# Cross-attention encoder on one core: values' bias moved from TensorE to VectorE in layers 1 and 2, and one ScalarE conversion moved behind an exponential

## Chip, cores and metric

One core of a Trainium2 chip runs the whole batch of 64. The metric is the device time of one execution in microseconds (us); three runs of the kernel before have 2658.95, 2658.97 and 2659.08, median 2658.97.

## What is computed

For each of the 64 batches (x: 256 x 256, context: 77 x 256), cut to what matters:

```
attn = softmax(x @ ctx^T);  ti = attn @ ctx
enc  = tanh([x, ti] @ W + b) + x                      # the align stage
k = v = ctx                                           # layer 0; later layers: k = v = enc
for i in 0..2:
    Q, K, V = relu(enc @ Wq[i] + bq[i]), relu(k @ Wk[i] + bk[i]), relu(v @ Wv[i] + bv[i])
    out = softmax(mask(Qh Kh^T / 8)) * query_mask @ Vh          # 4 heads of 64
    enc = gamma * (out + enc - mean) / (std + 1e-8) + beta
    enc = leaky_relu(enc @ Wff[i] + bff[i]) + enc
    k = v = enc
```

## The kernel before

A unit is one layer of one batch. Three batches are in work at a time, chains a, b and c; a round is their 3 x 3 units, and a batch left over goes through the last rounds as a fourth chain. The engines' programs are written out by hand, each with semaphore waits of its own, and all walk through the same list of steps: `run_steps` builds a *period* for each unit from an `early` and a `late` part, and a step name that an engine doesn't know is skipped. In a period three units are in work: `project` (its natural layout, queries, keys, mask row), `attend` (the unit before: scores, maxes, exponentials, values, turning the probabilities, mix, back) and `feed` (two before: normalization, feed-forward, encode). In the first periods of a round the align stage of later batches (`opening`, `closing`) comes in between. Rounds 1 to 17 run in a hardware loop, the others are unrolled; TensorE's loop turns between `early` and `late` (its back edge lies between queries and the turns), the other engines' loops between periods.

Products in the f32r type are made of three matmuls of high and low parts (`three`, L535). A tensor's high part is a ScalarE copy (enc_hi, `encode`, L811), the low part POOL's difference of tensor and high part (enc_lo, L942), each in two halves m = 0, 1. The steps that matter here:

- TensorE: `values` (L654) adds x Wv in the PSUM bank BANK_V, by a block of 128 keys, and then as a last matmul (L665) the bias: a matrix of ones times bv_split, whose rows 0 and 32 hold the high and low part of bv. `queries` (L619) waits for both low halves, `norm` (L735) for z, `mix` (L703) for v and for four turned probabilities, two of them copied by VectorE (L1054) and two by ScalarE (L860); `back` (L719) waits for att_t.
- ScalarE: `encode`, `exps` (four exponentials for each half of the queries, L851), `natural_out`, `values_out` (L838, relu and mask from PSUM to v), two turned probabilities, `norm_out` (ln_t), `keys_out`, `row_out`, `mix_out` (att_t), `feed_out` (ff).
- VectorE: `maxes` (L1048), `spread` and `center` (statistics and z), `queries_out` (L1027), two turned probabilities (L1054), `norm_parts` (ln_hi, ln_lo), `row_out`, `blend` (res, L1083), `leak` (L1126).
- POOL: kt, enc_t (L938), enc_lo, the square root (L929).

The bias matmul is this line, for every layer:

```python
mm = pe.matmul(out, ones_r[:, 0:n], bv_split[:, u.l, :], start=False, stop=True)
```

Of the kernel before, what the change touches and what calls it, by code (L numbers as in the profile page):

```python
# [17 lines left out]
P = 128  # L18
# [12 lines left out]
class Unit:  # L31
# [4 lines left out]

    it: object
# [8 lines left out]
    projected: object  # L46


def build_program(nc, x_t, ctx_t, ctx_n, w_align, w_qkvf, columns, bv_row, identity, out_t):
# [14 lines left out]
    with ExitStack() as ctx:  # L64
# [25 lines left out]
        bv_split = sb("bv_split", [P, LAYERS, D], F32R)  # L90

# [40 lines left out]
        kt_raw = sb("kt_raw", [P, DT, S])  # L132

# [50 lines left out]
        bias_rd = sem("bias_rd")  # L184
        pad_rd = sem("pad_rd")
# [10 lines left out]
        th_rd, x0_rd, x0hi_rd, x0lo_rd = (sem(s) for s in ("th_rd", "x0_rd", "x0hi_rd", "x0lo_rd"))  # L196

# [18 lines left out]
        def unit(it, l, c):  # L216


            if not isinstance(it, int):
                n = it * PER_ROUND + (l * CHAINS + c)  # L220
                return Unit(it, c, l, n, it * PER_ROUND + (l * CHAINS + c - CHAINS), it * CHAINS + c, it + 1, it * CHAINS + c,
                            it * (CHAINS * (LAYERS - 1)) + (l * CHAINS + c + 1),
                            it * PER_ROUND + (1 if c == 2 else c + 2 - PER_ROUND))
            if it < 0 or it >= ROUNDS:
                return None
            fourth = c == FOURTH
            if it < JOINT:
                n = it * PER_ROUND + (l * CHAINS + c)
                encoded = it * CHAINS * (LAYERS - 1) + (l * CHAINS + c + 1)
            else:  # L230
                n = JOINT * PER_ROUND + joint.index((it, l, c))
                encoded = JOINT * CHAINS * (LAYERS - 1) + sum(1 for i in joint[:n + 1 - JOINT * PER_ROUND] if i[1] < LAYERS - 1)
# [15 lines left out]
            return Unit(it, c, l, n, before, b, 1 if fourth else it + 1, batches - 1 if fourth else it * CHAINS + c, encoded, projected)  # L248
# [32 lines left out]
        def run_steps(fori, do, turns_amid=False):  # L281
# [6 lines left out]
            def period(it, l, c):  # L288
# [27 lines left out]
                project, attend, feed, coming = at(0), at(1), at(2), at(-1)  # L316
# [11 lines left out]
                def early():  # L328
# [13 lines left out]
                    else:  # L342
# [13 lines left out]
                def late():  # L356
# [56 lines left out]
                    step("encode", feed)  # L413
                    step("align_scores", opening)
# [119 lines left out]
        def _(pe):  # L534
# [107 lines left out]
            def row(u):  # L642

                pe.wait_ge(v_rd, u.n)
# [9 lines left out]
            def values(u, b):  # L654
# [112 lines left out]
            pe.wait_ge(bias_rd, 3)  # L767
            pe.wait_ge(w_split, 2)
# [12 lines left out]
        def _(act):  # L781
# [56 lines left out]
            def values_out(u):  # L838
                act.wait_ge(keepv_rd, u.n + 1)
                act.wait_ge(v_mm, u.n + 1)  # L840
                for b, (t, n) in enumerate(key_blocks(u.l)):
                    ins = act.activation(v[u.c][0:n, b, :, 0:DH], bank2(BANK_V)[0:n, b, :].rearrange("p (h d) -> p h d", h=HEADS),
                                         ACT.Relu, scale=keep_v[0:n, b:b + 1])
                ins.then_inc(v_rd, 1)

            def exps(u, s):
                n = T_CTX if u.l == 0 else S
                for j in range(HEADS):
                    if j % 2 == 0:
# [3 lines left out]
                if s == ST - 1:  # L853
                    act.activation(none_exp[:], nmax[:], ACT.Exp).then_inc(nexp_rd, 1)

# [19 lines left out]
            def feed_out(u):  # L875
                act.wait_ge(enc_rd, u.n * DT)
                for m in range(DT):
# [4 lines left out]
                         encode_first=encode_first, encode=encode, natural_out=natural_out, keys_out=keys_out,  # L882
                         row_out=row_out, values_out=values_out, mix_out=mix_out, norm_out=norm_out, feed_out=feed_out)

            def do(name, u):
                if name.startswith("exps_"):
# [9 lines left out]
            act.wait_ge(const_rd, 4)  # L896
            run_steps(loop_of(act), do)
# [53 lines left out]
        def _(dve):  # L951
# [151 lines left out]

            def center(u):
# [18 lines left out]
            def leak(u):  # L1123
                for m in range(DT):
                    dve.wait_ge(u_rd, u.n * DT + (m + 1))
                    dve.scalar_tensor_tensor(ff[:, m, :], ff[:, m, :], LEAK, ff[:, m, :], ALU.mult, ALU.max).then_inc(ffl_rd, 1)  # L1126
                    if hurried(u):
# [5 lines left out]
                         weights=weights, blend_0=blend_0, blend_1=blend_1, spread=spread, center=center, norm_parts=norm_parts, leak=leak)  # L1133
# [42 lines left out]
```

## Time and profile before

| | |
|---|---|
| median of three runs | 2658.97 us |
| the profiled execution, its own time | 2659.93 us |
| its span (first to last instruction) | 2657.8 us |
| TensorE, busy | 2620.8 us, 99% |
| TensorE, loading weights (beside the matmuls) | 2289.1 us, 86% |
| VectorE (DVE), busy | 2276.0 us, 86% |
| ScalarE (ACT), busy | 2044.3 us, 77% |
| GpSimd (POOL), busy | 1070.1 us, 40% |

Busy time counts an instruction from start to end, and neighbours overlap: what one takes of an engine is the distance of the starts. A number in brackets at the end of a timeline row is the idle time of the engine before it, with what ended it.

### The profile page before, as it was taken

What the parts mean: (1) busy time and instruction counts of PE and PEld (TensorE: products, weight loads), DVE (VectorE), ACT (ScalarE), POOL (GpSimd) and SP (SyncE); (2) the same over time, 40 slices, a digit from 0 to 9 for tenths busy, and PEclk for the clock granted to TensorE, in tenths of its full rate; (3) what the DMA queues carried; (4) which work ended last, traced back from release to release, by engine and by line L of the source; (5) the groups of instructions that cost most, each with busy time, mean ns of one, the idle gap of its engine ahead of it and who ended that gap; (6) DMA issues with size and microseconds to landing.
All of it is one profiled execution on the core that took longest, in us unless ns stands there. A gap on an engine that the chain in (4) does not pass through costs nothing.

```text
span 2657.8 us, 72125 instructions
## 1 busy us (share of the span) xinstructions
PE 2620.8 (99%) x21760; PEld 2289.1 (86%) x21760; DVE 2276.0 (86%) x8457; ACT 2044.3 (77%) x7617; POOL 1070.1 (40%) x1498
## 2 busy tenths in 40 slices
PE   7999999999999999999999999999999999999998
PEld 6888888888888888888888888888888888888886
DVE  6888888888888888888888888888888888888887
ACT  4777777777777777777777777777777777777776
POOL 3343434343443434343434434343434344344332
PEclk9999999999999999999999999999999999999999
DMA  3010100000000101000000001010100000000000
GB/s 99 8 33 2 33 6 29 16 18 17 18 27 8 33 1 33 6 29 10 25 17 18 27 8 33 2 33 3 32 6 29 16 18 27 8 20 14 14 2 17
DMA packets 62526, 52.72 MB, mean 20 GB/s; under 512 B 20450, under 2 KB 62114, under 8 KB 62116
## 3 DMA queue, kind: packets, MB, share of 16 engines
q1 hardware_dynamic: 62116, 47.69, 5.9%
q8 instruction: 205, 3.36, 0.5%
q14 instruction: 205, 1.68, 0.2%
HBM read 30.89 MB, written 16.78 MB: 18 GB/s over the span
## 4 chain that ended last, share of the span: by engine, by line
PE 90%; ACT 4%; DVE 3%; issue 2%; POOL 1%; DMA 0%; SPq 0%; ACTq 0%; DVEq 0%; POOLq 0%
PE ps L536 15%; PE ps L538 12%; PE ps L537 12%; PE ps L681 11%; PE ps L715 10%; PE ps L700 10%; PE ps L722 4%; PE ps L741 3%; PE ps L616 3%; PE ps L604 2%; PE ps L636 2%; PE ps L560 2%; ACT prob L851 2%; PE ps L665 1%; DVE res L1083 1%
## 5 line engine op out<-in xcount | busy, mean ns | idle before, releaser
L851 ACT ACTIVATE prob<-ps,nmax 128x256 f32<-128x256 f32 (+1 forms) x1536 | 625.8, 430 | 43.6 <-DVE nmax L1048 43.6
L1048 DVE TENSOR_REDUCE nmax<-ps 128x2 f32<-128x512 f32 (+1 forms) x768 | 397.7, 559 | 20.4 <-PE ps L681 17.6
L851 ACT ACTIVATION_READ_ACCUMULATOR prob<-ps,nmax 128x1 f32 x1536 | 326.7, 213 | 0.0
L700 PE MATMUL ps<-ident,prob 128*128 128x128 f32 (+1 forms) x2560 | 312.8, 273 | 5.1 <-ACT prob L851 4.8
L879 ACT ACTIVATE ff<-ps,cols 128x256 f32<-128x256 f32 x384 | 181.9, 474 | 146.0 <-PE ps L538 139.7
L700 PEld LDWEIGHTS ps<-ident,prob 128*128 128x128 f32 (+1 forms) x2560 | 284.6, 142 | 9.3 <-ACT prob L851 7.6
L536 PE MATMUL ps<-ln_hi,w_hi 128*128 128x256 f32 x768 | 250.0, 326 | 2.4 <-DVE ln_lo L1121 2.4
L538 PE MATMUL ps<-ln_hi,w_lo 128*128 128x256 f32 x768 | 215.5, 281 | 0.0
L537 PE MATMUL ps<-ln_lo,w_hi 128*128 128x256 f32 x768 | 215.5, 281 | 0.0
L866 ACT ACTIVATE ln_t<-ps,cols 128x256 f32<-128x256 f32 x384 | 208.5, 634 | 4.6 <-PE ps L741 4.6
L1054 DVE COPY prob_t<-ps 128x512 f32<-128x512 f32 (+1 forms) x384 | 211.2, 590 | 0.0
L925 POOL TENSOR_TENSOR kt_a<-kt_raw,keep_row 128x256 f32<-128x256 f32 (+1 forms) x126 | 76.8, 630 | 325.1 <-ACT keep_row L836 323.2
L925 POOL TENSOR_TENSOR kt_c<-kt_raw,keep_row 128x256 f32<-128x256 f32 (+1 forms) x126 | 76.2, 626 | 309.2 <-ACT keep_row L836 309.2
L925 POOL TENSOR_TENSOR kt_b<-kt_raw,keep_row 128x256 f32<-128x256 f32 (+1 forms) x126 | 81.2, 666 | 290.3 <-ACT keep_row L836 290.3
L1126 DVE SCALAR_TENSOR_TENSOR ff<-ff 128x256 f32<-128x256 f32 x384 | 162.2, 450 | 35.6 <-ACT ff L879 35.6
L873 ACT ACTIVATE att_t<-ps 128x256 f32<-128x256 f32 x384 | 154.4, 418 | 47.6 <-PE ps L715 46.9
L860 ACT ACTIVATE prob_t<-ps 128x512 f32<-128x512 f32 (+1 forms) x384 | 190.8, 581 | 0.1
L1118 DVE CAST ln_hi<-ln_t 128x256 fp32r<-128x256 f32 x384 | 109.2, 298 | 82.5 <-ACT ln_t L866 71.0
L829 ACT ACTIVATE kt_raw<-ps,bk_scaled 128x256 f32<-128x256 f32 (+1 forms) x384 | 153.0, 484 | 12.7 <-PE ps L538 9.1
L929 POOL TENSOR_TENSOR std<-var,half 128x2 f32<-128x2 f32 x192 | 134.2, 699 | 68.7 <-DVE var L1062 68.7
L1058 DVE BATCH_NORM_STATS2 bn<-res 128x6 f32<-128x256 f32 x384 | 159.8, 416 | 2.2 <-issue 2.2
L804 ACT ACTIVATE th<-ps,cols 128x256 f32<-128x256 f32 x128 | 60.7, 474 | 128.9 <-PE ps L604 128.9
(316 smaller groups left out, 9186.9 us busy)
## 6 DMA issues: line engine op xcount, KB each, us to landing
out_t<-final SPq DMA_DIRECT2D x64, 256.0 KB, 2.2
xt_a<-in_x_t SPq DMA_DIRECT2D x21, 256.0 KB
xt_b<-in_x_t SPq DMA_DIRECT2D x21, 256.0 KB
xt_c<-in_x_t SPq DMA_DIRECT2D x21, 256.0 KB
prob_t<-in_w_qkvf SPq DMA_DIRECT2D x6, 512.0 KB, 4.2
ct_a<-in_ctx_t SPq DMA_DIRECT2D x21, 77.0 KB
cn_a<-in_ctx_n SPq DMA_DIRECT2D x21, 77.0 KB
ct_b<-in_ctx_t SPq DMA_DIRECT2D x21, 77.0 KB
```

Source lines behind the costliest of these rows:

```text
L536: pe.matmul(out, a_hi, b_hi, start=first, stop=False)
L537: pe.matmul(out, a_hi, b_lo, start=False, stop=False)
L538: return pe.matmul(out, a_lo, b_hi, start=False, stop=last)
L681: mm = pe.matmul(bank2(2 * s + j // 2)[:, j % 2, 0:n], qt[u.c][rows, h // 2, s * P:(s + 1) * P], kt[u.c][rows, h // 2, 0:n], start=True, s ...
L700: mm = pe.transpose(bank2(j)[0:n, b, s * P:(s + 1) * P], prob[:, s, j, t:t + n], ident[:])
L715: mm = pe.matmul(ps[rows, BANK_MIX + m, 0:S], v[u.c][0:n, b, h, :], prob_t[0:n, j, b, :], start=b == 0, stop=b == len(blocks) - 1)
L851: act.activation(prob[:, s, j, 0:n], bank2(2 * s + j // 2)[:, j % 2, 0:n], ACT.Exp, bias=nmax[:, s, j:j + 1], accum_out=p_sum[:, s, j:j + ...
L860: act.activation(prob_t[0:n, j, 0:nb, :], bank2(j)[0:n, 0:nb, :], ACT.Copy).then_inc(pta_rd, 1)
L866: act.activation(ln_t[:, m, :], bank2(BANK_ZT)[:, m, :], ACT.Identity, bias=col(COL_BETA, u.l, m), scale=col(COL_GAMMA, u.l, m)).then_inc( ...
L925: pool.tensor_tensor(kt[u.c][:, m, 0:n], kt_raw[:, m, 0:n], keep_row[:, 0:n], ALU.mult).then_inc(kt_rd, 1)
L1048: dve.tensor_reduce(nmax[:, s, 2 * pair:2 * pair + 2], bank2(2 * s + pair)[:, :, 0:n], AX.X, ALU.max, negate=True).then_inc(max_rd, 1)
L1054: dve.tensor_copy(prob_t[0:n, j, 0:nb, :], bank2(j)[0:n, 0:nb, :]).then_inc(ptd_rd, 1)
```

## The change

In layers 1 and 2 `values` ends with the last of the three-matmul products; the ones-times-bias matmul stays in layer 0. Ahead of the loops TensorE makes two such matmuls once and ScalarE copies the result, both biases in all 128 partitions, to bv_rows. A new VectorE step `values_bias`, behind `maxes_1`, adds bv_rows to BANK_V and writes v_raw in SBUF, and `values_out` of the later layers reads v_raw and waits for it. `exps_0` of the later layers is split in the first exponential and the three others, and the second half of `encode` stands between the two, a period later than before; where the next period attends layer 0 it stays where it was.

```diff
                         step("spread", feed)
                         step("scores_1", attend)
-                        step("exps_0", attend)
+                        step("exp_first", attend)
+                        step("encode_second", fed)
+                        step("exps_others", attend)
                         step("values_1", attend)
                         step("maxes_1", attend)
+                        step("values_bias", attend)
                         step("center", feed)
...
                     step("encode", feed)
+                    step("encode_first_half", feed)
+                    if project is None or project.l == 0:
+                        step("encode_second", feed)
...
                 for k in range(DT):
-                    three(out, a_hi[u.c][:, k, t:t + n], a_lo[u.c][:, k, t:t + n], w_hi[:, u.l, 2, k, :], w_lo[:, u.l, 2, k, :],
-                          k == 0, False)
-                mm = pe.matmul(out, ones_r[:, 0:n], bv_split[:, u.l, :], start=False, stop=True)
+                    mm = three(out, a_hi[u.c][:, k, t:t + n], a_lo[u.c][:, k, t:t + n], w_hi[:, u.l, 2, k, :], w_lo[:, u.l, 2, k, :],
+                               k == 0, k == DT - 1 and u.l > 0)
+                if u.l == 0:
+                    mm = pe.matmul(out, ones_r[:, 0:n], bv_split[:, u.l, :], start=False, stop=True)
...
+            for l in range(1, LAYERS):
+                mm = pe.matmul(ps[:, BANK_V, (l - 1) * D:l * D], ones_r[:], bv_split[:, l, :], start=True, stop=True)
+            mm.then_inc(bv_mm, 1)
...
-            def encode(u):
+            def encode(u, m):
                 if u.l == LAYERS - 1:
                     return
-                for m in range(DT):
-                    act.wait_ge(enc_rd, u.n * DT + (m + 1))
-                    act.activation(enc_hi[u.c][:, m, :], enc_t[u.c][:, m, :], ACT.Copy).then_inc(enchi_rd, 1)
+                act.wait_ge(enc_rd, u.n * DT + (m + 1))
+                act.activation(enc_hi[u.c][:, m, :], enc_t[u.c][:, m, :], ACT.Copy).then_inc(enchi_rd, 1)
...
             def values_out(u):
                 act.wait_ge(keepv_rd, u.n + 1)
-                act.wait_ge(v_mm, u.n + 1)
+                if u.l == 0:
+                    act.wait_ge(v_mm, u.n + 1)
+                else:
+                    act.wait_ge(vraw_rd, u.later)
+                source = bank2(BANK_V) if u.l == 0 else v_raw
...
+            act.wait_ge(bv_mm, 1)
+            act.activation(bv_rows[:].rearrange("p l d -> p (l d)"), ps[:, BANK_V, 0:(LAYERS - 1) * D], ACT.Copy).then_inc(bvrows_rd, 1)
...
+            def values_bias(u):
+                dve.wait_ge(v_mm, u.n + 1)
+                dve.wait_ge(v_rd, u.n)
+                dve.wait_ge(bvrows_rd, 1)
+                dve.tensor_tensor(v_raw[:], bank2(BANK_V), bv_rows[:, u.l - 1].unsqueeze(1).broadcast_to([P, ST, D]), ALU.add
+                                  ).then_inc(vraw_rd, 1)
```

How ScalarE's program stands before, in the loop, from feed_out of the last period that attends layer 0 into the next one, with the exponentials of chain a's layer 1 (ISA and REGISTER_ALU rows are the sequencer's own, for waits):

```order
L879 ACTIVATE ff<-ps,cols 128x256 x2
L816 ACTIVATE enc_hi_b<-enc_t_b 128x256 x2
L850 ISA
L851 ACTIVATE prob,p_sum<-ps,nmax 128x256 x2
L850 REGISTER_ALU
L851 ACTIVATE prob,p_sum<-ps,nmax 128x256 x2
L850 REGISTER_ALU
L851 ACTIVATE prob,p_sum<-ps,nmax 128x256 x2
L850 REGISTER_ALU
L851 ACTIVATE prob,p_sum<-ps,nmax 128x256 x2
```

And after the change:

```order
L921 ACTIVATE ff<-ps,cols 128x256 x2
L842 ACTIVATE enc_hi_b<-enc_t_b 128x256
L886 ISA
L887 ACTIVATE prob,p_sum<-ps,nmax 128x256
L842 ACTIVATE enc_hi_b<-enc_t_b 128x256
L887 ACTIVATE prob,p_sum<-ps,nmax 128x256
L886 REGISTER_ALU
L887 ACTIVATE prob,p_sum<-ps,nmax 128x256 x2
L886 REGISTER_ALU
L887 ACTIVATE prob,p_sum<-ps,nmax 128x256 x2
L886 REGISTER_ALU
L887 ACTIVATE prob,p_sum<-ps,nmax 128x256 x2
```

The second enc_hi_b has moved over the first exponential.

VectorE before, in the loop, in the period behind a round's last unit: from the second pair of maxes over z to the first instruction on the context of a batch to come. Behind it come the other four of these, then qt_a (two instructions) and the two copies prob_t, before and after the change alike:

```order
L1048 TENSOR_REDUCE nmax<-ps 128x2
L1047 REGISTER_ALU
L1048 TENSOR_REDUCE nmax<-ps 128x2
L1106 TENSOR_SCALAR std_eps<-std 128x2
L1108 RECIPROCAL rstd<-std_eps 128x2
L1112 TENSOR_SCALAR z<-res,mv,rstd 128x256 x2
L997 ISA
L998 CAST ct_hi_c<-ct_c 128x2x77
```

And after the change:

```order
L1092 TENSOR_REDUCE nmax<-ps 128x2
L1091 REGISTER_ALU
L1092 TENSOR_REDUCE nmax<-ps 128x2
L1149 REGISTER_ALU
L1153 TENSOR_TENSOR v_raw<-ps,bv_rows 128x512
L1158 TENSOR_SCALAR std_eps<-std 128x2
L1160 RECIPROCAL rstd<-std_eps 128x2
L1164 TENSOR_SCALAR z<-res,mv,rstd 128x256 x2
L1041 ISA
L1042 CAST ct_hi_c<-ct_c 128x2x77
```

v_raw stands behind the last max, and z and all that follows behind it.

## Rows read from the trace of the kernel before

**Rows 1.** The page: busy time of the engines; the chain that ended last.
```profile
PE 2620.8 (99%) x21760; PEld 2289.1 (86%) x21760; DVE 2276.0 (86%) x8457; ACT 2044.3 (77%) x7617; POOL 1070.1 (40%) x1498
...
PE 90%; ACT 4%; DVE 3%; issue 2%; POOL 1%; DMA 0%; SPq 0%; ACTq 0%; DVEq 0%; POOLq 0%
```

**Rows 2.** Groups by form, TensorE: line, tiles, count | busy us, mean ns | idle before.
```profile
L665 PE MATMUL ps<-bv_split,ones_r 128*128 128x256 f32 x256 | 71.5, 279 | 0.0
```

**Rows 3.** Timeline, TensorE, query matmuls: start us, us, what.
```profile
1303.42 0.28 PE L537 MATMUL ps<-enc_lo_b,w_hi 128*128 128x256 f32 x1
...
1304.72 1.91 PE L700 MATMUL ps<-ident,prob 128*128 128x128 f32 x16
```

**Rows 4.** Timeline, TensorE, a middle period and the next one's start.
```profile
1312.43 1.14 PE L681 MATMUL ps<-kt_b,qt_b 64*128 64x256 f32 x8
...
1316.85 0.36 PE L536 MATMUL ps<-enc_hi_c,w_hi 128*128 128x256 f32 x1
...
1318.36 1.91 PE L700 MATMUL ps<-ident,prob 128*128 128x128 f32 x16
...
1324.06 0.44 PE L722 MATMUL ps<-ident,att_t 128*128 128x128 f32 x2
...
1326.05 1.14 PE L681 MATMUL ps<-kt_c,qt_c 64*128 64x256 f32 x8
```

**Rows 5.** Timeline, ScalarE, the same period; in brackets the idle time before.
```profile
1314.31 0.42 ACT L816 ACTIVATE enc_hi_c<-enc_t_c 128x256 fp32r<-128x256 f32 x1 [1.30 <-POOL enc_t_c L938]
...
1314.99 0.42 ACT L816 ACTIVATE enc_hi_c<-enc_t_c 128x256 fp32r<-128x256 f32 x1 [0.27 <-POOL enc_t_c L938]
1315.32 0.46 ACT L851 ACTIVATE prob<-ps,nmax 128x256 f32<-128x256 f32 x1
...
1317.11 0.48 ACT L851 ACTIVATE prob<-ps,nmax 128x256 f32<-128x256 f32 x1
...
1317.56 0.49 ACT L851 ACTIVATE prob<-ps,nmax 128x256 f32<-128x256 f32 x1
...
1323.35 0.51 ACT L873 ACTIVATE att_t<-ps 128x256 f32<-128x256 f32 x1
```

**Rows 6.** Timeline, POOL, the same period.
```profile
1314.93 1.42 POOL L943 TENSOR_TENSOR enc_lo_c<-enc_t_c,enc_hi_c 128x256 fp32r<-128x256 f32 x2
```

**Rows 7.** Timeline, VectorE, the same period.
```profile
1318.56 0.88 DVE L1027 TENSOR_SCALAR qt_c<-ps,cols 128x256 f32<-128x256 f32 x2 [0.38 <-PE ps L538]
...
1322.14 0.68 DVE L1118 CAST ln_hi<-ln_t 128x256 fp32r<-128x256 f32 x2 [0.80 <-ACT ln_t L866]
```

**Rows 8.** Groups by form, VectorE: a max from PSUM, a two-input subtraction.
```profile
L1048 DVE TENSOR_REDUCE nmax<-ps 128x2 f32<-128x512 f32 x512 | 328.6, 683 | 3.6 <-issue 2.9 <-PE ps L681 0.7
...
L1121 DVE TENSOR_TENSOR ln_lo<-ln_t,ln_hi 128x256 fp32r<-128x256 f32 x384 | 150.4, 433 | 0.0
```

**Rows 9.** Timeline, VectorE, period behind a round's last unit; the copies of another round.
```profile
1246.22 1.29 DVE L1048 TENSOR_REDUCE nmax<-ps 128x2 f32<-128x512 f32 x2 [0.17 <-issue]
...
1252.27 1.27 DVE L1054 COPY prob_t<-ps 128x512 f32<-128x512 f32 x2
...
1256.27 1.79 DVE L1083 SCALAR_TENSOR_TENSOR res<-ps,rscale,enc_n_c 128x64 f32<-128x64 f32 x8 [0.16 <-PE ps L722]
...
1741.38 1.27 DVE L1054 COPY prob_t<-ps 128x512 f32<-128x512 f32 x2
```

**Rows 10.** Timeline, TensorE, the same two periods.
```profile
1253.91 1.95 PE L715 MATMUL ps<-prob_t,v_c 128*64 128x256 f32 x16
1255.79 0.44 PE L722 MATMUL ps<-ident,att_t 128*128 128x128 f32 x2
...
1743.53 1.30 PE L715 MATMUL ps<-prob_t,v_c 128*64 128x256 f32 x10
```

**Rows 11.** Busy times by stretch: us, five engines, then PEclk, DMA share, GB/s.
```profile
2647.00:2657.00 10.00, 3.85 (x16) 3.12 (x16) 2.82 (x8) 1.97 (x4) 1.44 (x2) 0.54 0.13 46
1200.00:1322.00 122.00, 121.90 (x1021) 106.79 (x1020) 105.87 (x395) 95.46 (x358) 50.15 (x70) 1.00 0.06 19
```

More of the change, by code:

```diff
@@ L46 @@
     projected: object
+    later: object
 def build_program(nc, x_t, ctx_t, ctx_n, w_align, w_qkvf, columns, bv_row, identity, out_t):
@@ L132, in build_program @@
         kt_raw = sb("kt_raw", [P, DT, S])
+        v_raw = sb("v_raw", [P, ST, D])
         nmax = sb("nmax", [P, ST, HEADS])
@@ L229, in unit @@
                 encoded = it * CHAINS * (LAYERS - 1) + (l * CHAINS + c + 1)
+                later = it * CHAINS * (LAYERS - 1) + ((l - 1) * CHAINS + c + 1)
             else:
                 n = JOINT * PER_ROUND + joint.index((it, l, c))
-                encoded = JOINT * CHAINS * (LAYERS - 1) + sum(1 for i in joint[:n + 1 - JOINT * PER_ROUND] if i[1] < LAYERS - 1)
+                so_far = joint[:n + 1 - JOINT * PER_ROUND]
+                encoded = JOINT * CHAINS * (LAYERS - 1) + sum(1 for i in so_far if i[1] < LAYERS - 1)
+                later = JOINT * CHAINS * (LAYERS - 1) + sum(1 for i in so_far if i[1] > 0)
             if l == 0:
@@ L247, in unit @@
             projected = None if it == 0 and c < 2 else unit_number(*opened) + 1
-            return Unit(it, c, l, n, before, b, 1 if fourth else it + 1, batches - 1 if fourth else it * CHAINS + c, encoded, projected)
+            return Unit(it, c, l, n, before, b, 1 if fourth else it + 1, batches - 1 if fourth else it * CHAINS + c, encoded, projected, later)
         def unit_number(it, l, c):
@@ L314, in opened_at @@
                     return unit(it + 1, 0, k - 1) if k in (1, 2) else None
-                project, attend, feed, coming = at(0), at(1), at(2), at(-1)
+                project, attend, feed, fed, coming = at(0), at(1), at(2), at(3), at(-1)
                 if coming is not None and coming.l > 0:
@@ L642, in row @@
             def row(u):
-                pe.wait_ge(v_rd, u.n)
+                if in_first_round(u) and u.n == 0:
+                    pe.wait_ge(bvrows_rd, 1)
+                else:
+                    pe.wait_ge(v_rd, u.n)
                 if u.l == 0:
@@ L839, in values_out, with exps @@
                 act.wait_ge(keepv_rd, u.n + 1)
-                act.wait_ge(v_mm, u.n + 1)
+                if u.l == 0:
+                    act.wait_ge(v_mm, u.n + 1)
+                else:
+                    act.wait_ge(vraw_rd, u.later)
+                source = bank2(BANK_V) if u.l == 0 else v_raw
                 for b, (t, n) in enumerate(key_blocks(u.l)):
-                    ins = act.activation(v[u.c][0:n, b, :, 0:DH], bank2(BANK_V)[0:n, b, :].rearrange("p (h d) -> p h d", h=HEADS),
+                    ins = act.activation(v[u.c][0:n, b, :, 0:DH], source[0:n, b, :].rearrange("p (h d) -> p h d", h=HEADS),
                                          ACT.Relu, scale=keep_v[0:n, b:b + 1])
                 ins.then_inc(v_rd, 1)
-            def exps(u, s):
+            def exps(u, s, slots=range(HEADS)):
                 n = T_CTX if u.l == 0 else S
-                for j in range(HEADS):
-                    if j % 2 == 0:
+                for j in slots:
+                    if j % 2 == 0 or j == slots[0]:
                         act.wait_ge(max_rd, u.n * (2 * ST) + (2 * s + j // 2 + 1))
@@ L854, in exps, with exp_first, exps_others @@
                     act.activation(none_exp[:], nmax[:], ACT.Exp).then_inc(nexp_rd, 1)
+            def exp_first(u):
+                exps(u, 0, [0])
+            def exps_others(u):
+                exps(u, 0, range(1, HEADS))
             def turn(u, j):
@@ L1132, in _ @@
                          align_rest_then=align_rest_then, start=start, keep=keep, queries_out=queries_out, row_out=row_out,
-                         weights=weights, blend_0=blend_0, blend_1=blend_1, spread=spread, center=center, norm_parts=norm_parts, leak=leak)
+                         weights=weights, blend_0=blend_0, blend_1=blend_1, values_bias=values_bias, spread=spread, center=center, norm_parts=norm_parts, leak=leak)
             def do(name, u):
```

15 lines of the change are left out of this document (12 added, 3 removed).

## The prediction

> **What bounds the kernel now.** I read the page's busy shares and the chain that ended last first [rows 1]: TensorE is busy 99% of the span and is 90% of the chain. Its waits are short and few, so a matmul that goes is time saved, unless the engines that feed TensorE can't keep the faster pace. The groups by form give the bias matmuls of layers 1 and 2, 256 of them [rows 2]; their 279 ns is a latency. What one takes from its neighbours is the spacing of starts: in the run of query matmuls, of the same shape, eleven spacings take 1304.72 - 1303.42 = 1.30 us, 0.118 us each [rows 3]. Then I read one middle period, four engines side by side, for how late each input of TensorE comes [rows 4 to 7], and last the one period of a round in which VectorE has no idle time [rows 9, 10].
>
> **The middle period.** From scores to scores it lasts 1326.05 - 1312.43 = 13.63 us [rows 4]. ScalarE waits 1.30 and 0.27 us for the two halves of enc_t (POOL's sums), then works without a gap until att_t at 1323.35, which ends at 1323.86; TensorE takes it (back_0) at 1324.06 [rows 4, 5]. So that input is 0.20 us early, and it is the tightest one. The fifth exponential starts at 1317.11 and the sixth at 1317.56, and TensorE's turn of the fifth starts at 1318.36: 0.8 us behind the fact that ScalarE is on to the next [rows 4, 5]. The low parts that queries needs end at 1314.93 + 1.42 = 1316.35, the queries start at 1316.85: 0.50 us [rows 4, 6]. VectorE waits 0.38 us for TensorE's queries and 0.80 us for ln_t [rows 7].
>
> **The removed matmuls.** 2 in each of the 128 later-layer units: 256 x 0.118 = 30.2 us, 0.236 us a unit, all of it on the path where TensorE runs without a gap. Layer 0 keeps its own. The Trainium skill, "TensorE: Matmul & The Clock Gate", Back-to-back issue gap, gives 262 cycles for 256 columns, 0.109 us at 2.4 GHz: by it the term would be 27.9 us and the forecast 2.3 us higher. The trace shows 0.118 [rows 3], and the trace's number is used.
>
> **The added VectorE instruction.** values_bias reads 512 columns of PSUM. The 512-column max from PSUM takes 683 ns [rows 8], the 512-column copy 1.27 us for two [rows 9]: 0.60 us from one start to the next. A second input can't make it cheaper than these, so 0.60 is the lower end. The upper end is twice the 256-column two-input subtraction, 2 x 0.433 = 0.87 [rows 8]. I take 0.60, since the reads from PSUM of the same size agree on it.
> - In a middle period it stands ahead of center, queries_out and the turn's copies. 0.38 us of it goes into the wait for queries, the rest into the 0.80 us before ln_hi [rows 7]: 1.18 us of idle time cover even 0.87. z, now done before VectorE's idle time begins at 1318.18, comes 0.6 us later, by about 1318.8; the norm transposes that read it stand behind the 16 turns, which last until about 1320.1 [rows 4]. I cost it at nothing there; without that cover it would be 0.60 a period.
> - In the period that follows the last unit of a round (layer 2 of chain c attended, layer 0 of chain a projected) nothing covers it. From its first max at 1246.22 VectorE has no idle time until 1256.1, where it waits 0.16 us for TensorE's back_0 [rows 9]. The two prob_t copies end at 1252.27 + 1.27 = 1253.54, and mix, which needs both, starts at 1253.91: 0.37 us later [rows 9, 10]. I looked at all 20 such places: 0.34 to 0.89 us, 0.57 in the mean; the two shown are 0.37 and 1743.53 - 1742.65 = 0.88. The spread is TensorE's: there is a gap of changing length at its loop's back edge, between queries and turn. After the change the copies end 0.60 later, and TensorE would be there 0.236 earlier. With 0.05 for the hand-over (VectorE's res starts at 1256.27, 0.04 behind back_0's end at 1256.23 [rows 9, 10]) TensorE waits 0.60 + 0.236 + 0.05 - 0.57 = 0.32 us in the mean, 20 times: **+6.4 us**. What is late next is blend, where VectorE waits for TensorE again, so VectorE's delay goes no further than TensorE's. At 0.87 us for the add it would be 20 x 0.59 = 12 us.
>
> **Values' way out.** values_out now waits for VectorE instead of TensorE, and all of ScalarE's late part is queued behind that wait. v_raw would be there by about 1317.7, and ScalarE comes to it after eight exponentials and natural_out, about 2 us behind the fifth exponential's 1317.11 [rows 5]; the read from SBUF instead of PSUM changes 0.1 us at most. Nothing. In the one last unit, without queries to fill the time, the add is on the path: +0.4, between 0 and 0.6.
>
> **The moved high part.** The second half of enc_t's high part now stands behind the first exponential, in 5 periods of a round. ScalarE used to wait 0.27 us for the sum; now the exponential (0.45 from start to start [rows 5]) fills that wait, and the half follows with its input there. Before: half, wait, half, exponential: 1314.31 to about 1315.77 for the second exponential. After: half at 1314.31, exponential 0.33 behind it (as 1315.32 behind 1314.99), half 0.45 later, next exponential at 1315.42, 0.35 us earlier. This is a gain of slack, not of time: att_t's 0.20 us, which alone is less than the 0.236 by which TensorE gets faster, becomes 0.20 + 0.35 - 0.236 = 0.31. The price is on POOL's queue: its second subtraction waits for this half, and spread's pow stands behind it. The half would end at about 1315.5, POOL's first subtraction ends at 1314.93 + 1.42 / 2 = 1315.64 [rows 6]: no delay, and queries' 0.50 shrink by the 0.236 only. In the first later-layer period of a round the exponential must wait for VectorE's max, and the half comes about 0.3 us later there; queries has room for that too.
>
> **Program start.** Two matmuls and one ScalarE copy of 512 columns come before the loops. TensorE's first work waits for VectorE's split until 9.1 us anyway. Between -0.5 and +1; I take 0.
>
> **The sum** against the profiled execution's 2659.93 us (span 2657.8): -30.2 + 6.4 + 0.4 = -23.4. The median of the runs is 2658.97, 0.96 below the profiled one, so 2635.6.
>
> **Rivals.**
> - *All of it (12%).* The single VectorE-bound period absorbs the add, because VectorE gets ahead there with ScalarE: -30, **2629**. Against it: VectorE's blend just before waits for TensorE, so it can't get ahead.
> - *ScalarE paces (15%).* The move frees little of the 0.35 us, because the first exponential waits for its max everywhere. Then back_0 comes late: 0.236 - (0.20 - 0.05) = 0.09 us in each of the 108 other later-layer periods, 9.7 us: **2645**.
> - *No gain (5%).* The loop leak, POOL's sum, high part, exponentials, ln_t, VectorE's parts, blend, leak is the true pace at 13.6 us, and TensorE merely fits it. Then only its waits grow: within 5 us of **2659**. For it: 0.20 us is little. Against it: ScalarE's waits on TensorE in the same loop.
> - *Slower: the add lands on the path (5%).* VectorE's idle 1.18 us turns out to be the shadow of its own lateness, each later input moves with it, and every later-layer unit pays 0.60 - 0.236: 128 x 0.364 = +46.6, **2705**. It decides once the add takes more than the idle time that does not move along. Against it: the ln_t wait is set by ScalarE, whose queue isn't delayed by the add.
> - *Slower: the clock (1%).* New waits 20 times over could let TensorE's clock drop: the granted clock is 0.54 in the stretch behind the idle time at the program's end, against 1.00 in the middle [rows 11]. If each let TensorE run at about half its pace for the rest of a period, some 9 us, it would be 20 times that on top of the forecast: 2816. The middle's own gaps of up to 0.5 us at the loop's edge come with 1.00, so waits of 0.3 should too. The Trainium skill, the same page, A second HAM failure mode: psum-queue depth-cycling, says that frequent short idle gaps between groups of matmuls let the clock swing; this is that rival.
> - *That it does not do what it says*: the 256 matmuls are gone by the code, so I give that nothing of its own.
>
> **Chances.** Forecast 61%, own range 2631 to 2641 (add at 0.60 to 0.87, start and end). A difference under 0.2%, 5.3 us, can't be told from none. Faster: 61 + 12 + 15 and 1 for a mixture = 89%; same 5%; slower 6%. The range takes in the full gain and the ScalarE-paced case, 2628 to 2647.
>
> **What would show it.** Right: L665's group 256 fewer; middle periods of 13.39 us; a TensorE wait in front of mix on VectorE's copy, 20 times, 0 to 0.55 us each, 6 us in all; VectorE's wait before ln_hi shrunk to about 0.3 us and the one for queries gone; ScalarE's second wait for enc_t gone. Wrong: waits on att_t or ln_lo of many periods (ScalarE paces), a middle period of over 13.5 us, v_raw of over 0.9 us, or waits on enc_lo in front of queries.

## The result, and the profile after

The changed kernel takes 2638.72 us (median of 4 runs, 2637.48 to 2639.83), beside 2659.02 for the kernel before in the same session (2658.95 to 2659.36): a ratio of 0.9923, 95% interval 0.9911 to 0.9934, or 20.3 us less. The forecast was 2635.6 with 2628 to 2647. The profiled execution took 2639.03 us, its span is 2637.2, which is 20.6 less than before.

The page after the change, busy time of the engines and the chain that ended last (before: [rows 1]):

```profile
PE 2594.2 (98%) x21506; PEld 2263.4 (86%) x21506; DVE 2339.1 (89%) x8585; ACT 2043.0 (77%) x7618; POOL 1075.0 (41%) x1498
...
PE 81%; DVE 9%; ACT 6%; issue 2%; POOL 1%; DVEq 0%; DMA 0%; SPq 0%; POOLq 0%; ACTq 0%
```

TensorE has 254 matmuls fewer (256 gone, 2 new ones ahead of the loops). It still makes up most of the chain, but VectorE's share has grown from 3% to 9%. Where that is shows in the waits of TensorE (us in total, times, longest), which had no such line before:

```profile
PE ps L739 <- DVE prob_t L1098: 9.0, 20, 0.5
```

These are 19 of the 20 periods behind a round's last unit and the very last unit of the program. One of them looks like this in TensorE's timeline (the mix that started at 1253.91 without a wait in [rows 10]):

```profile
1244.93 1.95 PE L739 MATMUL ps<-prob_t,v_c 128*64 128x256 f32 x16 [0.47 <-DVE prob_t L1098]
```

A middle period after the change, TensorE (before: [rows 4]):

```profile
1316.59 1.14 PE L705 MATMUL ps<-kt_c,qt_c 64*128 64x256 f32 x8
...
1320.79 0.36 PE L556 MATMUL ps<-enc_hi_a,w_hi 128*128 128x256 f32 x1
...
1322.29 1.91 PE L724 MATMUL ps<-ident,prob 128*128 128x128 f32 x16
...
1327.99 0.44 PE L746 MATMUL ps<-ident,att_t 128*128 128x128 f32 x2
...
1330.00 1.14 PE L705 MATMUL ps<-kt_a,qt_a 64*128 64x256 f32 x8
```

From scores to scores it is 1330.00 - 1316.59 = 13.41 us, where it was 13.63. The same period on ScalarE (before: [rows 5]):

```profile
1318.47 0.42 ACT L842 ACTIVATE enc_hi_a<-enc_t_a 128x256 fp32r<-128x256 f32 x1 [1.29 <-POOL enc_t_a L982]
1318.79 0.46 ACT L887 ACTIVATE prob<-ps,nmax 128x256 f32<-128x256 f32 x1
...
1319.24 0.40 ACT L842 ACTIVATE enc_hi_a<-enc_t_a 128x256 fp32r<-128x256 f32 x1
1319.55 0.46 ACT L887 ACTIVATE prob<-ps,nmax 128x256 f32<-128x256 f32 x1
...
1325.25 1.08 ACT L908 ACTIVATE ln_t<-ps,cols 128x256 f32<-128x256 f32 x2
...
1327.26 0.44 ACT L915 ACTIVATE att_t<-ps 128x256 f32<-128x256 f32 x1
```

The 0.27 us wait for the second half is gone, and the second exponential starts 1.08 us behind the first high part; before it was 1315.32 + 0.45 - 1314.31 = 1.46 [rows 5]. The move frees 0.38 us. On VectorE (before: [rows 7]) the new addition stands ahead of the rest, the wait for queries is gone, and the one ahead of ln_hi has shrunk from 0.80 to 0.41:

```profile
1321.15 0.68 DVE L1153 TENSOR_TENSOR v_raw<-ps,bv_rows 128x512 f32<-128x512 f32 x1
1321.75 0.16 DVE L1158 TENSOR_SCALAR std_eps<-std 128x2 f32<-128x2 f32 x1
...
1322.79 0.87 DVE L1071 TENSOR_SCALAR qt_a<-ps,cols 128x256 f32<-128x256 f32 x2
...
1325.98 0.68 DVE L1170 CAST ln_hi<-ln_t 128x256 fp32r<-128x256 f32 x2 [0.41 <-ACT ln_t L908]
```

To see where the 20.6 us come from I took, in both timelines, the time from one mix to the next, by the unit whose mix ends it, over 16 rounds of the loop (means, us):

| mix of | before | after | bias alone | move alone | align_split later | two adds |
|---|---|---|---|---|---|---|
| layer 1, chain a | 15.55 | 15.32 | 15.32 | 15.57 | 15.32 | 15.38 |
| layer 1, chain b | 13.63 | 13.41 | 13.42 | 13.63 | 13.41 | 13.39 |
| layer 1, chain c | 13.63 | 13.41 | 13.61 | 13.64 | 13.40 | 13.42 |
| layer 2, chain a | 13.62 | 13.41 | 13.66 | 13.62 | 13.41 | 13.40 |
| layer 2, chain b | 13.64 | 13.41 | 13.65 | 13.64 | 13.40 | 13.42 |
| layer 2, chain c (last) | 13.14 | 13.27 | 14.11 | 12.96 | 12.75 | 13.87 |
| the next round's first | 11.60 | 11.60 | 11.61 | 11.62 | 11.87 | 11.67 |

The other layer-0 mixes are the same within 0.03. So the change saves 0.225 us in a period that is not behind a last unit (107 of them, -23.9 in all; one saves only 0.04). It pays 0.13 in one that is, in the loop, and +2.2 over all 20 such places. The very last unit takes 11.52 instead of 11.04 (+0.48). That is -21.2.

The rest is no clear price or gain of the change. The first mix starts at 45.41 instead of 44.85 (+0.56); but in the ten kernels below whose program start is the same, it starts anywhere from 43.64 to 45.21. Three single periods of the unrolled part behind the loop differ by -1.81, +0.90 and +1.66, +0.75 in all; 1.3 of the 1.81 is one stop of TensorE in the trace before that the trace after lacks. What follows the last mix is 0.69 us shorter. What makes these differences, that stop apart, stays open. With them the sum is -20.6.

### The profile page after: what moved, and what is told of

It reads as the page before. It is cut to its first block, busy times and chain, and to the rows that moved or that the text cites. A ratio compares the mean times of both kernels' runs of the same rounds, so it can differ in the third digit from the quotient of the medians.

```text
span 2637.2 us, 71873 instructions
## 1 busy us (share of the span) xinstructions
PE 2594.2 (98%) x21506; PEld 2263.4 (86%) x21506; DVE 2339.1 (89%) x8585; ACT 2043.0 (77%) x7618; POOL 1075.0 (41%) x1498
## 4 chain that ended last, share of the span: by engine, by line
PE 81%; DVE 9%; ACT 6%; issue 2%; POOL 1%; DVEq 0%; DMA 0%; SPq 0%; POOLq 0%; ACTq 0%
PE ps L556 13%; PE ps L558 12%; PE ps L557 12%; PE ps L739 10%; PE ps L705 10%; PE ps L724 8%; PE ps L746 4%; PE ps L765 3%; PE ps L636 3%; PE ps L624 2%; ACT prob L887 2%; PE ps L580 2%; DVE res L1127 2%; PE ps L656 2%; DVE nmax L1092 1%
## 5 line engine op out<-in xcount | busy, mean ns | idle before, releaser
L1173 DVE TENSOR_TENSOR ln_lo<-ln_t,ln_hi 128x256 fp32r<-128x256 f32 x384 | 153.4, 441 | 0.0
```

## The experiments

Each ran beside the kernel before on the same chip; the ratio to it counts, since chips differ. Kernels of one session: the first four beside 2661.05 us (2658.86 to 2664.06, 21 runs), the next four beside 2660.16 (2657.18 to 2663.11, 10 runs), the last three beside 2659.13 (2656.12 to 2662.98, 15 runs).

**Bias alone.** The changed kernel, but both halves of the encode stay where they were before:

```diff
                         step("exp_first", attend)
-                        step("encode_second", fed)
                         step("exps_others", attend)
...
-                    if project is None or project.l == 0:
-                        step("encode_second", feed)
+                    step("encode_second", feed)
```

> Only the bias part of the change; both halves of the high part stand where they stood before. My theory (the move gives ScalarE slack that the faster TensorE needs): att_t was 0.20 us early, less 0.05 for the hand-over, less the 0.22 us a middle period by which TensorE is faster, so back_0 waits 0.07 us in each of about 100 periods: 7 us more than the changed kernel's 2638.7, 2646. Rival A (the move is worth nothing): 2638.7, no wait on att_t. Rival B (ScalarE's loop is the true pace, and the move alone unlocked the gain): the middle period stays at 13.6 us, about 2660.

Measured: 2659.3 us (2655.12 to 2668.06, 11 runs), ratio 0.9995 [0.9986, 1.0004]. The whole gain is gone, not a third of it. My reading of the slack fell here, and the rival that the prediction calls "No gain" held for this kernel. Its timelines show what paces it. ScalarE:

```profile
1318.10 0.42 ACT L839 ACTIVATE enc_hi_c<-enc_t_c 128x256 fp32r<-128x256 f32 x1 [1.37 <-POOL enc_t_c L979]
...
1318.78 0.42 ACT L839 ACTIVATE enc_hi_c<-enc_t_c 128x256 fp32r<-128x256 f32 x1 [0.27 <-POOL enc_t_c L979]
1319.11 0.46 ACT L884 ACTIVATE prob<-ps,nmax 128x256 f32<-128x256 f32 x1
...
1325.27 1.09 ACT L905 ACTIVATE ln_t<-ps,cols 128x256 f32<-128x256 f32 x2
...
1331.73 0.42 ACT L839 ACTIVATE enc_hi_a<-enc_t_a 128x256 fp32r<-128x256 f32 x1 [1.38 <-POOL enc_t_a L979]
```

VectorE, from ln_hi to the leak (L1175):

```profile
1326.00 0.68 DVE L1167 CAST ln_hi<-ln_t 128x256 fp32r<-128x256 f32 x2 [0.81 <-ACT ln_t L905]
...
1328.37 0.21 DVE L1082 TENSOR_SCALAR masked<-any_keep,some_keep 128x1 f32<-128x1 f32 x1
1328.50 1.62 DVE L1124 SCALAR_TENSOR_TENSOR res<-ps,rscale,enc_n_b 128x64 f32<-128x64 f32 x8
1330.03 0.42 DVE L1099 BATCH_NORM_STATS2 bn<-res 128x6 f32<-128x256 f32 x1
1330.37 0.74 DVE L1175 SCALAR_TENSOR_TENSOR ff<-ff 128x256 f32<-128x256 f32 x2
```

These close to a ring: a chain of work that leads back to itself one period later. ScalarE works from enc_hi to ln_t with the one 0.27 us wait in it: 1325.27 - 1318.10 = 7.17. VectorE takes ln_t, and from ln_hi to the leak has no idle time: 1330.37 - 1325.27 = 5.10. The leak releases POOL's sum, and that the next enc_hi: 1331.73 - 1330.37 = 1.36. Together 13.63, with no wait for TensorE in it. TensorE now waits for it; the waits of TensorE:

```profile
PE ps L743 <- ACT att_t L912: 13.6, 73, 0.4
PE ps L721 <- issue: 7.4, 4, 2.0
```

The profiled execution of this kernel took 2666.02 us, 6.7 above the median, and its span is 27.0 us over the changed kernel's. About 21 us of that are periods made 0.2 to 0.3 us longer by the ring, the last unit's (13.52 in most rounds) among them; 9.4 are four long stops of TensorE at its loop's back edge, whose cause is open and which lift the last unit's mean in the table to 14.11; the start and single periods take 3.8 off.

The same ring can be added up in the kernel before. VectorE's and ScalarE's rows that I had not put side by side:

```profile
1321.38 1.11 ACT L866 ACTIVATE ln_t<-ps,cols 128x256 f32<-128x256 f32 x2
```

```profile
1324.65 1.66 DVE L1083 SCALAR_TENSOR_TENSOR res<-ps,rscale,enc_n_b 128x64 f32<-128x64 f32 x8
...
1326.56 0.74 DVE L1126 SCALAR_TENSOR_TENSOR ff<-ff 128x256 f32<-128x256 f32 x2
```

```profile
1327.92 0.42 ACT L816 ACTIVATE enc_hi_a<-enc_t_a 128x256 fp32r<-128x256 f32 x1 [1.29 <-POOL enc_t_a L938]
```

From enc_hi at 1314.31 [rows 5] to ln_t 7.07; to the leak 5.18 (the blend stretched a little by TensorE; 5.11 where it isn't, the median of the kernel above); to the next enc_hi 1327.92 - 1326.56 = 1.36 more. 7.07 + 5.11 + 1.36 is 13.54 at its shortest. TensorE's pace was 13.63. The slack was 0.09 us a period, and the bias gives TensorE 0.225.

**Move alone.** The bias stays on TensorE, so values_bias and the wait for it go; the second half moves:

```diff
-                    mm = three(..., k == 0, k == DT - 1 and u.l > 0)
-                if u.l == 0:
-                    mm = pe.matmul(out, ones_r[:, 0:n], bv_split[:, u.l, :], start=False, stop=True)
+                    three(..., k == 0, False)
+                mm = pe.matmul(out, ones_r[:, 0:n], bv_split[:, u.l, :], start=False, stop=True)
```

> Only the moved half; the bias stays on TensorE in all layers (the two matmuls and the copy ahead of the loops are kept). My theory: slack alone, no time, 2659 within 1, middle period 13.63 us. Rival: the move shortens the loop by itself, 0.1 us or more in 100 periods, under 2649.

Measured: 2657.84 us (2656.25 to 2659.76, 11 runs), ratio 0.9989 [0.9980, 0.9998]. Nothing changes in the middle periods (13.63), as is to be expected of a shorter ring that TensorE doesn't wait for. Only the last unit's period falls, from 13.14 (13.0 to 13.5 by the round) to a constant 12.96: the stops of TensorE at the loop's back edge are gone.

So neither part gains by itself what can well be measured, 1.3 and 3 us, and both together 20.

**Align_split later.** The third batch's align_split of VectorE (0.82 us) goes from ahead of the copies to behind row_out, on the changed kernel:

```diff
                         step("values_out", attend)
-                        if closing is None:
-                            step("align_split", opening)
...
-                    if few_keys or closing is not None:
-                        step("align_split", opening)
+                    step("align_split", opening)
```

> The changed kernel, and in the period behind a round's last unit VectorE's six instructions on the coming context (0.8 us) stand behind row_out, as they do in the other periods, and no longer ahead of the copies of the turned probabilities. My theory (VectorE is late for mix there and only there): the copies end 0.8 us earlier, the 20 waits of mix, 9.0 us as shown, are gone, and 0.36 us a period come back: 2638.7 - 7.3 = 2631.4. Rival: VectorE's lateness moves on to blend or feed and the time stays at 2638.7.

Measured: 2636.78 us (2636.12 to 2639.59, 5 runs), ratio 0.9912 [0.9898, 0.9925]. In between, and within the noise of the changed kernel's 0.9923. The wait ahead of mix is gone and its period falls by 0.52, but the next one grows by 0.27. The split stands ahead of the blend there: res starts 3.26 us behind the start of mix instead of 2.42, and align_nmax, which follows without idle time, 5.79 instead of 5.52. And the program's first rounds start 4 us later, because there the split now stands behind the splits of all the weights (the first mix starts at 49.83 instead of 45.41). The wait is real, and taking it away gives more than the 0.36 us a period that I had expected; the place for the work was badly chosen.

**Two adds.** VectorE does the addition twice in each later-layer unit, once into a spare tensor:

```diff
+                dve.wait_ge(spare_rd, u.later - 1)
+                dve.tensor_tensor(v_spare[:], bank2(BANK_V), bv_rows[...], ALU.add).then_inc(spare_rd, 1)
                 dve.tensor_tensor(v_raw[:], bank2(BANK_V), bv_rows[...], ALU.add).then_inc(vraw_rd, 1)
```

> The changed kernel with VectorE's addition made twice in each later-layer unit, the first time into a tensor that nobody reads: 0.60 us more on VectorE per unit. My theory (the add costs time only where VectorE has no idle time): 20 x 0.60 = 12 us more, 2651; in the middle periods 0.41 us of idle ahead of ln_hi and the slack of ln_lo take it. Rival (VectorE's remaining idle 0.41 us is all there is): 0.19 us more in 108 further periods, 2671.

Measured: 2651.1 us (2650.68 to 2652.29, 5 runs), ratio 0.9965 [0.9952, 0.9979]. The middle periods stay at 13.39 to 13.42; the last unit's period takes it, 13.27 to 13.87, 0.60 x 20 = 12, and two others grow by 0.06 each. So even twice 0.60 us is hidden in four of the six later-layer places of a round and nearly so in the fifth, and at a last unit every further 0.60 is paid in full. That also rules out the rival by which it lands on the path everywhere.

**No bias, with the move**, and **no bias, without it.** These test whether the ring, rather than the addition, ate the gain. Of the changed kernel both leave out values_bias and the wait for it, so layers 1 and 2 have no bias of the values at all; the second also has both halves of the encode where they were before:

```diff
-                        step("values_bias", attend)
...
-                source = bank2(BANK_V) if u.l == 0 else v_raw
+                source = bank2(BANK_V)
```

> Leaves out the values' bias of layers 1 and 2 altogether (no matmul, no addition); the moved half of the encode stays. All times for a chip on which before takes 2659. Ring theory (before, TensorE's own 13.63 us a middle period stands beside an equally long ring that does without TensorE, and the move shortens that ring by about 0.33): with the ring at about 13.3, TensorE paces the middle periods at 13.41 as in the changed kernel, since VectorE's addition was hidden there; the period behind a round's last unit loses its wait, 13.27 to about 12.75, 20 x 0.52 = 10 us: about 2628, range 2626 to 2634. Rival: the addition paces part of the middle periods too (VectorE's 0.60 shows), they fall below 13.35 and the time below 2622.

Measured: 2631.13 us (2630.81 to 2632.74, 4 runs), ratio 0.9892 [0.9877, 0.9907]. Middle periods 13.40 to 13.42, the last unit's 12.84. TensorE paces the middle with or without the addition.

> No bias in layers 1 and 2 at all, and both halves of the encode where they stood before. Ring theory: the ring is as long as in the kernel before, so the middle periods stay at 13.60 to 13.66 although TensorE has 0.24 us less to do and VectorE has no addition: total 2648 to 2659. Rival (it was the addition on VectorE that ate the gain when the bias alone was moved): middle periods at 13.41 and the total about 2628, as without the bias but with the move.

Measured: 2647.78 us (2645.51 to 2650.07, 5 runs), ratio 0.9952 [0.9938, 0.9965]; the three middle periods at 13.48, 13.56 and 13.56. There is no addition here, TensorE could do 13.41, and the pace is 13.56: the ring of 13.54 worked out above. That is below the 13.60 to 13.66 that I had expected, and 0.09 less than in the kernel with the bias alone; the sum in PSUM, below, shows why.

**Flags later.** Bias alone again, with VectorE's four small operations of row_out behind the leak:

```diff
                     step("row_out", project)
+                    if not middle:
+                        step("row_flags", project)
...
                     step("leak", feed)
+                    if middle:
+                        step("row_flags", project)
```

> The bias on VectorE without the move of the encode, and VectorE's four small operations of row_out (none_keep, keep_v, some_keep, masked; 1.0 us from start to start) behind the leak in the middle periods instead of ahead of the blend. Ring theory: the ring through VectorE loses up to 0.36 us where the leak's second half then starts at ff's end (1330.34) instead of 1330.70, which is as much as the move took off: ring about 13.3, middle periods at 13.41, total 2638 to 2646. Rival (the encode's second half stands in the way of something else, such as the first exponential or att_t's read by back_0 alone): the order on VectorE doesn't matter, middle periods stay at 13.6 and the total at 2655 to 2661.

Measured: 2711.06 us (2708.98 to 2712.15, 5 runs), ratio 1.0192 [1.0178, 1.0206]: 50 us slower, which neither side had foreseen. VectorE, TensorE and ScalarE in one period of it:

```profile
1349.57 1.79 DVE L1129 SCALAR_TENSOR_TENSOR res<-ps,rscale,enc_n_b 128x64 f32<-128x64 f32 x8 [0.90 <-PE ps L748]
```

```profile
1350.08 0.38 PE L748 MATMUL ps<-ident,att_t 128*128 128x128 f32 x2
```

```profile
1356.10 0.47 ACT L889 ACTIVATE prob<-ps,nmax 128x256 f32<-128x256 f32 x1 [0.19 <-DVE nmax L1094]
```

I had cleared the way for the blend, but it can't start earlier: it needs back_0, and its second half back_1 at 1350.08, both behind att_t. From att_t to the leak it is 3.04 us (median) instead of 3.14, so only 0.10 is won, and the 1.0 us of flags now stands between the leak and the maxes, on the way to the exponentials (period 13.87). The ring has a second strand through TensorE that is only 0.10 us shorter, and the flags had been filling its time for nothing.

Most of the 50 us isn't there, though. The last unit's period, which the edit also takes as a middle one, grows from 13.14 to 14.91, 31.8 of the 49.3 us between the two spans. The flags stand ahead of a stretch in which VectorE has no idle time from its maxes to its copies, and the mix waits for these:

```profile
1278.66 1.95 PE L741 MATMUL ps<-prob_t,v_c 128*64 128x256 f32 x16 [1.10 <-DVE prob_t L1100]
```

**One more copy.** The changed kernel, with ScalarE copying the first high part once more:

```diff
             def encode_first_half(u):
                 encode(u, 0)
+                if u.l < LAYERS - 1:
+                    act.wait_ge(spare_rd, u.encoded - 1)
+                    act.activation(enc_spare[:], enc_t[u.c][:, 0, :], ACT.Copy).then_inc(spare_rd, 1)
```

> The changed kernel with ScalarE copying the first high part once more, into a spare tensor, ahead of the first exponential (0.33 us from start to start). Ring theory: that gives the ring back the 0.33 us that the move took off, so the middle periods go from 13.41 back to about 13.62 and the gain is gone: 2655 to 2662. Rival (my prediction's reading: ScalarE has 0.31 us of slack at att_t and 0.33 more costs 0.02 a period): 2639 to 2643.

Measured: 2650.69 us (2649.07 to 2653.36, 6 runs), ratio 0.9966 [0.9954, 0.9979]. The middle periods with an encode go to 13.58, 13.57 and 13.55 (the first only to 13.46), so the total loses about 11 us rather than 20. Neither side's total is met, 2655 to 2662 or 2639 to 2643. My own reading, 0.31 us of slack at att_t, would have let them stay. ScalarE in this kernel:

```profile
1337.33 0.42 ACT L844 ACTIVATE enc_hi_b<-enc_t_b 128x256 fp32r<-128x256 f32 x1 [1.38 <-POOL enc_t_b L987]
1337.65 0.40 ACT L850 ACTIVATE enc_spare<-enc_t_b 128x256 fp32r<-128x256 f32 x1
1337.95 0.45 ACT L892 ACTIVATE prob<-ps,nmax 128x256 f32<-128x256 f32 x1
1338.40 0.40 ACT L844 ACTIVATE enc_hi_b<-enc_t_b 128x256 fp32r<-128x256 f32 x1
```

The copy takes 0.30 from start to start. In the changed kernel enc_hi to ln_t is 1325.25 - 1318.47 = 6.78 us, so its ring is 6.78 + 5.11 + 1.36 = 13.25. With 0.30 more that is 13.55, and 13.57 is measured. So the ring holds in the periods; I had expected it to be back at 13.62.

**Bias alone, summed in PSUM.** VectorE writes the sum back where it read it, and ScalarE reads PSUM as before:

```diff
-                dve.tensor_tensor(v_raw[:], bank2(BANK_V), bv_rows[...], ALU.add)
+                dve.tensor_tensor(bank2(BANK_V), bank2(BANK_V), bv_rows[...], ALU.add)
...
-                source = bank2(BANK_V) if u.l == 0 else v_raw
+                source = bank2(BANK_V)
```

> The bias on VectorE without the move, as in the bias-only kernel, but VectorE writes the sum back into PSUM and ScalarE reads it there, as it read the values before. Theory: the ring is the sum of its parts, and one of them is ScalarE's reading of the values, which takes 0.80 us from v to prob_t out of the spare tensor in SBUF and 0.71 out of PSUM; so the ring is 13.56, not 13.65, which is what the kernel without any bias and without the move shows, and the ratio to before falls from 0.9995 towards its 0.995: 2647 to 2653 where before takes 2660. Rival: the addition itself delays the ring (values_out waiting for VectorE), the tensor's place doesn't matter and the time stays at 2659, the middle periods at 13.65.

Measured: 2654.23 us (2652.94 to 2660.16, 11 runs), ratio 0.9983 [0.9974, 0.9992]. From v to prob_t ScalarE takes 0.71 us in this kernel and 0.80 with v_raw in SBUF (medians of over a hundred places each), and the middle periods fall from 13.61, 13.66, 13.65 to 13.48, 13.56, 13.56, those of the kernel without any bias. The period came out as expected; the total did not, 2647 to 2653. I had taken it from the kernel without any bias, which has no addition to pay for at the last units, 7 us by the estimate below. The profiled execution, 2659.23, lies 5.0 above the median, and it also has long stops of TensorE at the loop's back edge (us in total, times, longest):

```profile
PE ps L721 <- issue: 9.9, 6, 1.9
```

**Keeps later.** The changed kernel with c_sum and the two keep masks of the third batch behind align_nmax:

```diff
                     step("align_probs", opening)
+                    if k == 0 and not few_keys:
+                        step("align_keeps", opening)
```

> The changed kernel with VectorE's c_sum and the two keep masks of the third batch (0.50 us) taken out of the stretch ahead of the mix behind a round's last unit and put behind align_nmax, where VectorE waits 0.28 us for scores; ct_hi and ct_lo stay, and nothing else moves. Theory (that stretch ends on VectorE's copies, 0.36 us late): the wait of the mix goes (13.27 to about 12.8), and since the work lands in an idle stretch and the start keeps its order, little comes back: 18 to 20 times 0.3 to 0.45 = 6 to 9 us below the changed kernel, 2630 to 2634 where before takes 2660. Rival (VectorE is without slack over the whole of that period, as when the whole split was moved and 0.27 of 0.52 came back in the next): 2 to 3 us below, 2636 to 2638.

Measured: 2634.28 us (2632.86 to 2638.04, 5 runs), ratio 0.9909 [0.9896, 0.9923], span 2632.4. The masks fall into VectorE's idle time, but not without a trace:

```profile
1247.75 0.32 DVE L1060 TENSOR_REDUCE align_nmax<-ps 128x2 f32<-128x154 f32 x1 [0.20 <-PE ps L585]
1247.99 0.41 DVE L1053 TENSOR_REDUCE c_sum<-cn_c 77x1 f32<-77x256 f32 x1
```

The mix's waits fall from 9.0 us to 1.2, its period from 13.27 to 12.97. Another period, of the round's third unit, grows by 0.13; why, stays open. Against the changed kernel it is 3.7 us by the ratios and 4.8 by the spans, between the 6 to 9 and the 2 to 3 us that the two theories gave; the two ratios' intervals overlap, so a few us less is likely and not shown.

**Both.** The kernel above with the sum written into PSUM too.

> Both of the above on the changed kernel (bias on VectorE, written into PSUM; the move; the keep masks later). Theory: TensorE paces the middle periods at 13.41 and the ring at 13.18 or 13.27 is hidden either way, so writing into PSUM adds nothing: within 1 us of the kernel with the keep masks alone, unless the addition's own duration differs between the two places. Rival: the ring still paces part of the periods, another 3 to 8 us fall away.

Measured: 2633.71 us (2633.12 to 2637.82, 4 runs), ratio 0.9908 [0.9893, 0.9923]: within 1 us of the one above. With the ring shorter than TensorE's time, its 0.09 us more or less don't count.

## Why the prediction came out, and where it was wrong

The forecast lies 3.1 us below the measured time, and the terms of its sum held but for their sizes. Its explanation of the moved half did not.

- *"So that input is 0.20 us early, and it is the tightest one"* is the step that failed. att_t was read at the place where TensorE takes it. What counts is how long the ring takes if TensorE is out of the way, and that is 13.54 us against 13.63: 0.09 us of slack, less than half of what I read. The sign was in the trace that I had: in a middle period VectorE's res starts without idle time ahead of it (1324.65, above), so it was VectorE's own chain, from ScalarE's ln_t on, that was as late as it could be.
- *"ScalarE paces ... 9.7 us"* was priced by that number. Without the move the gain is lost whole (ratio 0.9995). The prediction had the right ring in its list, under "No gain", and held it off with an argument that has no force: ScalarE's waits for TensorE stand on one strand of the ring, ahead of the two ff, while the strand over VectorE's blend has none at that time.
- *"A gain of slack, not of time"* for the move is right as far as it goes: alone it brings 3 us, none of them in the middle. I worked it out as 0.35, it is 0.38. The change holds together only by it: ring before 13.54, with the bias out of SBUF 13.63, less 0.38 is 13.25, under TensorE's 13.41. What is left is 0.16, not 0.31.
- *The removed matmuls*: 128 x 0.236 = 30.2 was too much; 0.225 a unit, so 28.8. In the two value blocks the time to the next matmul shrinks by 0.118 and 0.112, and the rest of the period grows by 0.01. The rule of the Trainium skill that I weighed there ("TensorE: Matmul & The Clock Gate", Back-to-back issue gap) gave 27.9; the measurement lies between the two, a little nearer to the page.
- *The addition*: 0.60 from start to start was right (680 ns in the record, 1321.15 to 1321.75), as was "nothing" in 108 places, shown by the second addition. At the 20 last units I had +6.4, that is 0.32 us of TensorE's wait; the waits are 9.0 us in all, the very last unit's included, 0.45 each. In time the loop's period changes by +0.13 where it would have fallen by 0.225, so the addition costs 0.35 there, 6.7 over the 20 places. The stops at the back edge were taken into the mean, and that worked because they vanish behind the wait.
- *Values' way out*: "changes 0.1 us at most. Nothing." It is 0.09 us, and nothing only because the move had made room. In the kernel with the bias alone it is 0.09 us of every period that the ring paces.
- *Start and end*: 0 taken for the start, and +0.56 between the two profiles, where ten other kernels with the changed one's start scatter over 1.6 us. For the addition in the very last unit +0.4 was taken; the unit takes 0.48 longer although its matmuls are 0.225 shorter, so it costs 0.7.
- *The clock*: the granted clock stayed where it was, 1.00 in the middle. Busy times by stretch of the changed kernel, the column behind the five engines being the granted clock (before: [rows 11]):

```profile
1200.00:1322.00 122.00, 121.43 (x1016) 106.19 (x1016) 109.48 (x404) 96.28 (x362) 50.37 (x70) 1.00 0.06 19
2625.00:2636.00 11.00, 3.60 (x16) 3.04 (x16) 3.33 (x11) 1.97 (x4) 2.59 (x4) 0.63 0.11 38
```

The total came out within 3.1 us because each error is small: 1.4 too much for the matmuls, 0.3 too little for the addition at the 20 places and 0.3 in the very last unit, 0.6 for the start, 0.75 in the three single periods, and 0.7 the other way behind the last mix. That is 2.7 together, where the two spans lie 2.8 from the forecast's sum. The wrong slack cost nothing, since the change held the remedy for it as well. That is luck in the reasoning: had the diff had the bias alone, the same argument would have forecast about 2645 and met 2659.

## What to carry to other kernels

Where a kernel runs in equal periods, add up each ring of work that leads back to itself one period later, with its waits for other engines taken out, and compare it with the bottleneck's own time; a look at how early one input comes tells less: here it read 0.20 us where the ring had 0.09. A row without idle time ahead of it on an engine that is "only 86% busy" is the place to begin. When the bottleneck gets faster than the next ring, the two edits belong in one change and have to be tested as one: each alone would have been thrown away here.

## What the runs showed of the hardware that I had not expected

- ScalarE reads the same 128x256 values 0.045 us slower from SBUF than from PSUM: 0.80 against 0.71 us for two, in every one of more than a hundred places in each kernel. The Trainium skill, "VectorE: DVE Perf Modes", The TRN2 errata, gives ScalarE 224 cycles and the elements for a source in SBUF and 172 for one in PSUM, at 1.2 GHz. The 52 cycles between them are 0.043 us, an estimate from that table, and the traces agree with it.
- TensorE stops at its loop's back edge, between queries and the turns, and how long depends on what else the kernel does. In the kernel before the period that holds it varies from 12.96 to 13.5 us from one round to the next. With the move alone it is 12.96 each time. With the bias alone it is 13.5, the wait for VectorE's copies included, and in 4 of 17 rounds 14.8 to 16.8, with stops of 1.6 to 2.0 us that no semaphore explains; that kernel also scatters most from run to run (2655 to 2668). What causes the stops stays open: no run here tells a late fetch of instructions from anything else.
- Four operations of 0.14 to 0.6 us, free where they stood, cost 50 us in all when moved by 3 us along the same engine.
